# The new-state products of a chunked scan moved directly behind the first group of output products

### Which function is being tuned?

```python
# 8 heads, 64 values (u) and 128 state entries (B, C) per head; B and C rotated by the cumulated angle
Bx_t = u_t[:, :, :, None] * Bp_t[:, :, None, :]
h = alpha * h + beta * Bx_prev + gamma * Bx_t
y_t = einsum('bhpn,bhn->bhp', h, Cp_t)
...
y = rmsnorm(y, rms_weight) @ out_proj_w.T
```

### What does the change do?

In the loop's list for TensorE, `new_state` of the preceding tile moves up from behind the second `value` product to directly behind the first `outputs` group, ahead of the second `project_bc` for group 1. `outputs` of group 0 and `new_state` then follow each other without a step of 128-column weights between them. No other engine's list changes.

```diff
                 block(4, widen, 1)
                 block(2, value, 0)
                 tile(1, outputs, 0)
+                carried(1, new_state)
                 tile(0, project_bc, 1, 0)
                 block(4, widen, 2)
                 block(2, value, 1)
-                carried(1, new_state)
                 tile(0, turn_over, 0, 1)
                 tile(2, project_out)
                 block(4, widen, 3)
```

### Where does the old version spend its time?

How to read it: one execution, slowest core, us unless ns; L and a number is a source line. 1 busy time by engine, 2 the same in 40 slices (tenths; PEclk the granted TensorE clock), 3 DMA queues, 4 the chain that set the end, 5 groups by cost and what they waited for, 6 DMA issues and landing times. The chain is left out here.

```text
span 685.8 us, 11420 instructions; the slowest of 8 cores (682.5 to 685.8 us)
## 1 busy us (share of the span) xinstructions
PE 617.9 (90%) x3512; PEld 488.8 (71%) x3512; DVE 429.7 (63%) x891; ACT 313.4 (46%) x686; POOL 312.4 (46%) x483
## 2 busy tenths in 40 slices
PE   4659779999999999999999986997988999879998
PEld 1348568888878888788877865786876776448886
DVE  5877556666666877858778564665158651236664
ACT  4768544444552555444555542554343223214443
POOL 3375255565535763456626432334018550045551
PEclk9868999999999999999999997999999888758887
DMA  8960380002000030020200234722297000032321
GB/s 228 319 189 2 145 219 24 24 25 63 24 17 9 24 94 23 13 74 24 78 16 1 77 114 151 258 77 70 54 197 80 1 0 1 2 99 65 91 74 41
DMA packets 48128, 52.98 MB, mean 77 GB/s; under 512 B 3074, under 2 KB 43779, under 8 KB 47171
## 3 DMA queue, kind: packets, MB, share of 16 engines
q1 hardware_dynamic: 48070, 52.26, 27.2%
HBM read 35.14 MB, written 14.75 MB: 73 GB/s over the span
## 5 line engine op out<-in xcount | busy, mean ns | idle before, releaser
L925 PE MATMUL bank<-w_bc,xnT 128*128 128x512 f32 x384 | 99.2, 400 | 2.4 <-PEq L148 2.4
L1157 ACT COPY turned_t<-bank 128x512 f32<-128x512 f32 x64 | 37.6, 587 | 111.0 <-PE bank L947 111.0
L925 PEld LDWEIGHTS bank<-w_bc,xnT 128*128 128x128 f32 x384 | 69.6, 188 | 19.4 <-issue 6.1
L1441 DVE TENSOR_TENSOR rot<-bank,params 128x512 f32<-128x512 f32 x64 | 43.9, 686 | 34.2 <-PE bank L925 31.8
L1325 POOL TENSOR_TENSOR turned_b<-rot 128x512 f32<-128x512 f32 x32 | 41.3, 1289 | 51.1 <-DVE rot L1442 51.1
L1534 DVE SCALAR_TENSOR_TENSOR conv<-bank,columns,conv 128x511 f32<-128x511 f32 (+3 forms) x60 | 37.4, 639 | 14.3 <-ACT conv L1221 12.1
L1442 DVE TENSOR_TENSOR rot<-bank,params 128x512 f32<-128x512 f32 x64 | 43.5, 679 | 0.0
L1325 POOL TENSOR_TENSOR turned_c<-rot 128x512 f32<-128x512 f32 x32 | 41.5, 1298 | 0.5 <-DVE rot L1442 0.4
L1148 ACT ACTIVATE own<-bound,params 128x128 f32<-128x128 f32 x128 | 41.0, 405 | 0.0
L957 PEld LDWEIGHTS bank<-turned_t 128*128 128x128 f32 x256 | 33.5, 195 | 6.8 <-ACT turned_t L1157 3.9
L1317 POOL TENSOR_TENSOR xnT<-xnT_raw,xnT 128x256 fp32r<-128x256 f32 x15 | 11.1, 738 | 59.0 <-ACT xnT L1137 58.8
(11 more groups left out here) (307 smaller groups left out, 1564.4 us busy)
## 6 DMA issues: line engine op xcount, KB each, us to landing
partial_dram<-filter_partial SPq DMA_DIRECT2D x2, 2048.0 KB, 11.3
el<-el_dram SPq DMA_DIRECT2D x32, 128.0 KB, 3.0
filter_spectrum<-partial_dram SPq DMA_DIRECT2D x4, 1024.0 KB
turn_in_signal<-arg_turn_in SPq DMA_DIRECT2D x1, 3072.0 KB, 11.6
tokens_then_pick<-arg_x SPq DMA_DIRECT2D x4, 512.0 KB
w_bc_raw<-arg_w_bc SPq DMA_DIRECT2D x1, 2048.0 KB, 15.0
taps<-arg_decay SPq DMA_DIRECT2D x2, 1024.0 KB
xnT_dram<-early_xT SPq DMA_DIRECT2D x4, 512.0 KB, 8.2
```

Source lines behind the costliest of these rows:

```text
L925: last = mm(p_bc[c][:, :], xnT[w.q % 2][p][:, k, :], w_bc[q][:, k, c * 1024 + g * W4:c * 1024 + (g + 1) * W4], start=(n == 0), stop=(n == ...
L1157: s_.copy(turned_t[g][c][:, :], p_tr[:, :]).then_inc(s[f"copy_{BC[c]}"], 1)
L1441: v_.tensor_tensor(heads(rot1[c][:, :]), heads(p_bc[c][:, :]), cos, ALU.mult)
```

### How long did it take before?

| what | value |
|---|---|
| device time, median of two runs | 698.68 us (688.91 and 708.45) |
| the profiled execution: time; span of its slowest core | 687.78 us; 685.8 us |
| busy over the span: TensorE, VectorE, ScalarE, GpSimd | 617.9, 429.7, 313.4, 312.4 us |
| from 300 to 350 us, busy: TensorE, VectorE, ScalarE, GpSimd | 49.78, 38.13, 23.16, 28.15 us |
| from 300 to 350 us, granted TensorE clock | 1.00 |
| `new_state` (L985) from 150 to 440 us | 192 products, 13.1 us busy |
| its weighed values in the turn shown below | written by GpSimd from 296.99, 1.04 us long |

### What was expected?

TensorE was taken to bound the token loop; one 64-column entry and exit fewer saves 0.30 us in each of fifteen turns, 4.5 us, which from 688 us gives 683.5 us, range 679.5 to 689.5 us.

### Faster or slower?

The kernel needs nearly the same time, 0.33% less.

The kernel after takes 687.24 us (median of 21 runs, 683.25 to 737.75) against 689.06 us (median of 20 runs) before: the ratio is 0.9967, with a 95% interval of 0.9956 to 0.9978. That is 0.33%, or 2.3 us (1.5 to 3.0 us by the interval), about half of what was forecast. The long runs in both series are disturbed ones, and the ratio leaves them out.

The account below looks back on a forecast made before the run.

Parts of the forecast that it names:

- The base: Whole kernel: the forecast saving was counted from the 688 us of an undisturbed execution.
- TensorE sets the pace of the loop: Token loop, 300 to 350 us: TensorE busy 49.78 of 50 us, so TensorE time taken out counts unless a wait replaces it.
- An entry and an exit of the 64-column form cost 0.30 us together: Loop turn: entering 0.20 us, leaving 0.15, together 0.35, taken as 0.30 us saved in each of fifteen turns.
- What the state products newly need stands ready: State products: exponential freeing their bank runs from 301.84 for 0.59 us, weighed values there at 298.0, output products start at 304.1.
- The slack of several microseconds before each user absorbs what is moved: Loop: slack before each user absorbs the 0.9 us later end of group 1's projection and VectorE work behind it.
- The strongest way to the other side: VectorE's rotation and later work delayed, TensorE waits 0.9 us in 15 turns: 13.5 us lost, kernel 697 us.

### Why was the prediction right on the saving and wrong on the waits?

The forecast was 683.5 us, 4.5 us of gain, with a range up to 689.5 us; the kernel takes 687.24 us, and the measured gain is 2.3 us (ratio to the kernel before 0.9967, interval 0.9956 to 0.9978). **The main cause of the outcome: a turn of the loop saves 0.30 us because one stay of TensorE in the 64-column form (a run of products whose weights have 64 columns, between steps with 128) goes, which is 4.5 us over fifteen turns, and three of them give back 1.96 us of it in waits for two banks.** That leaves 2.5 us. The step that failed is the one that put these waits at nothing: the prediction held that all that the state products newly need stands ready, and that the slack before each later user absorbs what is moved. The base was low too: the sum counted from 688 us, and the kernel before takes 689.06.

The turns are counted from 0. Turn 6 is the first with the shifted tokens of the feed-forward layer; turns 9 and 13 are those that hold the first four of the six product groups of the convolution's input.

- *TensorE sets the pace of the loop, so its time counts one to one.* This was right. Turns of 17.34, 23.00 and 25.54 us became 17.05, 22.71 and 25.23 us, and the stretch behind the loop kept its length (283.4 to 285.6 us on the eight cores before, 282.9 to 286.1 us after).
- *An entry and an exit of the 64-column form cost 0.30 us together.* This was right as a sum. In the turn read in advance, the way from the output group to the output projection took 5.15 us before and 4.85 us after. With the state products moved up but a projection left between them and the output group, a turn without steps of the other layers lasted 17.34 us as before, and the kernel took 689.61 us beside 688.23. The weight loads of that stretch lost one idle time of 0.33 us and one of 0.17 us. Over the whole loop the idle time of the weight loads ahead of the state products fell from 5.3 us (fifteen times) to 0.5 us (twice) on core 0. That the width of the weights is what counts, and not something else that the output and the state products share, is read from these idle times and not tried by itself. The parts of the sum came out less well: it had 0.20 us for entering and 0.15 for leaving, and the value products reached the next group only 0.10 us sooner, while the other three distances shrank by 0.10, 0.06 and 0.05 us. The step from 0.35 down to 0.30 us was argued with turns that lack the value product, but turns with it (25.54 to 25.23) and without it (17.34 to 17.05) save alike. So the match at 0.30 us is partly luck. The Trainium skill, page "TensorEngine Tiling (Array Packing)", section "When to Use Tiling", names a stationary side of up to 64 columns as a case for two-fold column tiling; no row here shows in which way the array is set for it, only what a passage between the two kinds of weights costs.
- *What the state products newly need stands ready.* This step failed in one turn of fifteen, turn 6, which lost 0.38 us against a turn that only gains. It was read from a single turn, in which ScalarE's exponential had read the bank of the state products 1.7 us before the output group began. In turn 6 ScalarE has two shifted-token steps ahead of the exponential. There the exponential ended at 189.88 us and the state products began at 189.98, and turn 6 lasted 20.08 us instead of 20.00. (Turns 10 and 14 have these steps too and gained 0.29 us all the same.) With ScalarE's exponential put one step earlier, and the fourth product group of the convolution's input moved as told in the next point, it lasted 19.74 us.
- *The slack of several microseconds before each user absorbs what is moved.* This is the step that cost most, 0.79 us in each of turns 9 and 13. It asked what the moved products would delay, and not what they had been covering. Between the third and the fourth product group of the convolution's input, which use the same bank, ScalarE and VectorE read it. The bank is free 4.13 us after the third group starts, in both kernels. With the state products in between, TensorE came back after 4.55 us, and there was no wait. Without them it waits, and turns 9 and 13 last 23.85 us instead of 23.36. With the fourth group moved behind the second output group, turn 9 lasted 23.10 us, and the kernel took 683.76 us beside 688.23. The Trainium skill, page "Perfetto Trace Analysis", section "Matmuls", advises that independent product groups rotate through different banks, so that one group's evacuation overlaps the next group's products; these rows agree, for the two groups that share a bank with only some 2 us of other work left between them are those that wait.
- *The strongest way to the other side: VectorE's delayed list holds TensorE 0.9 us in each turn.* This did not happen. The other turns show no loss, and with the fourth product group moved VectorE had the same list and the wait was gone. That the loss of 0.79 us in each of two turns comes near the 0.9 us named there is chance: it is the wait for a bank.

With the state products in the new place in the three losing turns alone, the loop was 1.05 us longer than before (277.09 against 276.04 us). With both waits taken away and the adjacency kept, the kernel took 683.13 us beside 688.23, 5.1 us less, somewhat more than the 4.5 us that were forecast for the change alone. Of these the turns 3 to 15 show 3.57 us; not all of the rest is accounted for.

### What carries over to other kernels?

Before a step is moved in a list of an engine that never idles, look at both sides of the hole it leaves: the step may have been the filler of a round trip through a bank. Compare the bank's free time with the time in which the engine returns. Where the loop's turns differ, read one turn of each kind; the turn that was taken as typical here had neither of the two waits. Groups of products with narrow weights are worth placing side by side, here at 0.30 us for each stay that goes.

### What did the runs show of the hardware that was not expected?

Behind the loop the granted clock can differ between pairs of cores of one die, in one execution. These are cores of the kernel with both waits taken away (span and mean granted clock), and TensorE's stretches from 520 to 600 us on two of them (length, busy us and count of TensorE, weight loads, VectorE, ScalarE, GpSimd; granted clock, DMA share, GB/s), core 0 first and core 6 second:

```profile
core 5: 658.4 us, clock 0.956
core 6: 680.7 us, clock 0.917
```

```profile
520.00:600.00 80.00, 70.39 (x272) 48.35 (x271) 41.56 (x78) 24.40 (x48) 42.23 (x59) 0.90 0.09 24
```

```profile
520.00:600.00 80.00, 79.23 (x269) 53.19 (x268) 34.60 (x62) 24.64 (x48) 30.90 (x43) 0.81 0.01 3
```

In the long convolution cores 6 and 7 were granted 0.81 of full speed, between the two levels of 1.2 and 2.4 GHz, in every stretch of 10 us from 480 to 600 us, and needed 283.6 and 284.0 us from the loop's last value projection (L939) to the end. Cores 0 to 5 were at 1.00 from 480 to 580 us and needed 261.3 to 263.9 us. The 0.90 of core 0 above is a mean: 1.00 up to 580 us, then 0.67 and 0.50 in the last two stretches of 10 us, in which TensorE was busy 4.12 and 8.14 us. In the profiles of all six kernels the cores of the pairs 0-1, 2-3, 4-5 and 6-7 had the level of 0.81 together or not at all. The time of the kernel is that of the slowest core, so this gains nothing as long as one pair is at 0.81. Only in one run of 662.35 us, of the kernel with the fourth product group of the convolution's input moved, were all eight cores free of it. The Trainium skill, page "TensorE: Matmul & The Clock Gate", Part 1, tells of a peak-current limiter that takes the whole die to 13/16 of the clock. The level of 0.81 agrees with these rows; the extent does not, since cores 4 and 5 ran without it while 6 and 7 had it.
